# Sixteen heads of graph attention as one run on one core: sums over all edges per head, rows split four heads ahead

## The diff under test

One block holds all 16 heads. For each head TensorE first sums over all edges (the three parts beside each other, 99 columns, from all 16 source tiles into 16 node tiles), then multiplies with the masks. VectorE adds the three parts when it takes those sums out of PSUM. The split rows are kept for two groups of four heads; the rows of the first group are split ahead of the heads, those of a later group during the heads of the group before, four source tiles per head, between the masks 9 to 14. The matmuls that opened and closed banks with zeros are dropped but for one of a single column per head.

```diff
-def heads_attend(pr, c, fac, seq_dram, arow_dram, hid_dram, H, DH, g, HG, keep=None):
+def heads_attend(pr, c, fac, seq_dram, arow_dram, hid_dram, H, DH, keep):
...
+    HG = 4
+    GROUPS = H // HG
...
+    PER, PER_ALL = 7, 4
+    BANKS, BANKS_ALL = -(-NT // PER), NT // PER_ALL
+    NM = 8
+    BY_ACT = [j for j in range(NT) if j % 4 != 3]
+    raws_upto = [sum(b <= j for b in BY_ACT) for j in range(NT)]
...
+        R = pr.sb("R", [P, 2 * HG, NT, PARTS, 2, W], BF16)
+        rest = [pr.sb(f"rest{b}", [P, HG, 2, W]) for b in range(4)]
+        seq = [pr.sb(f"seq{b}", [P, HG, DH]) for b in range(4)]
         arow = [pr.sb(f"arow{u}", [P, N]) for u in range(2)]
         M = [pr.sb(f"M{m}", [P, N], BF16) for m in range(NM)]
-        S = pr.sb("S", [P, NT, 2, W])
-        q = pr.sb("q", [P, NT, W])
-        den = pr.sb("den", [P, NT, 1])
-        acc = [pr.ps(f"acc{k}", [P, per, 2, W]) for k in range(banks)]
+        S = [pr.sb(f"S{u}", [P, NT, 2, W]) for u in range(2)]
+        T, q, den = pr.sb("T", [P, NT, W]), pr.sb("q", [P, NT, W]), pr.sb("den", [P, NT, 1])
+        y = [pr.sb(f"y{u}", [P, NT, DH]) for u in range(2)]
+        acc = [pr.ps(f"acc{k}", [P, PER, 2, W]) for k in range(BANKS)]
+        acc_all = [pr.ps(f"acc_all{k}", [P, PER_ALL, PARTS, W]) for k in range(BANKS_ALL)]
+        def split_steps(mult, first, second, jobs):
+            at = {}
+            for n, pair in enumerate(jobs):
+                for v, step in enumerate((mult, first, second)):
+                    at[9 + 3 * n + v] = (step, pair)
+            return at
+        def pairs_of(h):
+            g, hh = h // HG + 1, h % HG
+            return [[(g, 4 * hh + v) for v in pair] for pair in ((0, 1), (2, 3))] if g < GROUPS else []
...
+            for j in range(4):
+                load_seq(0, j)
+            load_arow(0)
+            load_arow(1)
+            load_next(0, range(4, NT))
+            load_next(1, range(4))
+            for h in range(H):
+                g, hh = h // HG, h % HG
+                sp.wait_ge(mask_done, NT * (h + 1))
+                if h + 2 < H:
+                    load_arow(h + 2)
+                if hh < HG - 1 and g + 1 < GROUPS:
+                    load_next(g + 1, range(4 * hh + 4, 4 * hh + 8))
+                elif g + 2 < GROUPS:
+                    load_next(g + 2, range(4))
+                sp.wait_ge(y_done, h + 1)
+                sp.dma_start(hid_dram.rearrange("(t p) n -> p t n", p=P)[:, :, cols(h, DH)], y[h % 2][:]) \
+                    .then_inc(hid_stored[h % 2], 16)
             for u in range(2):
+                sp.wait_ge(hid_stored[u], 16 * (H // 2))
+        @block.scalar
+        def _(act):
+            def cast(g, j, p):
+                b, n = j % 4, 4 * g + j // 4
+                act.wait_ge(rest_done[b], 4 * n + 2 + p)
+                if g >= 2:
+                    act.wait_ge(mask_used, NT * HG * (g - 1))
+                nc.scalar.copy(R[:, HG * (g % 2):HG * (g % 2 + 1), j, p].rearrange("p h v w -> p h (v w)"),
+                               rest[b][:].rearrange("p h v w -> p h (v w)")).then_inc(cast_done[b], 1)
+            def raw(h, j):
+                n = NT * h + j
+                if n >= NM:
+                    act.wait_ge(mask_used, n - NM + 1)
+                nc.scalar.activation(M[j % NM][:], arow[h % 2][:], ACT.Relu, bias=fac[:, 5, j, h:h + 1], scale=STEEP) \
+                    .then_inc(raw_done, 1)
+            def copy_sums(h):
+                if h >= 2:
+                    act.wait_ge(y_done, h - 1)
+                for k in range(BANKS):
+                    n = min(PER, NT - k * PER)
+                    act.wait_ge(sums_done, BANKS * h + k + 1)
+                    nc.scalar.copy(S[h % 2][:, k * PER:k * PER + n], acc[k][:, 0:n]).then_inc(sums_read, 1)
+            act.sem_inc(sums_read, BANKS)
+            for four in range(NT // 4):
+                for p in range(2):
+                    for b in range(4):
+                        cast(0, 4 * four + b, p)
+            for h in range(H):
+                act.wait_ge(a_loaded[h % 2], 16 * (h // 2) + 16)
+                steps = split_steps(None, 0, 1, pairs_of(h))
+                for j in range(NT):
+                    if j in steps and steps[j][0] is not None:
+                        for g, t in steps[j][1]:
+                            cast(g, t, steps[j][0])
+                    if j in BY_ACT:
+                        raw(h, j)
+                    if j == 5 and h:
+                        copy_sums(h - 1)
+            copy_sums(H - 1)
         @block.vector
         def _(dve):
+            def weigh(g, j):
+                b, n = j % 4, 4 * g + j // 4
+                dve.wait_ge(seq_loaded[b], 16 * n + 16)
+                if n:
+                    dve.wait_ge(rest_done[b], 4 * n)
+                factor = fac[:, 0:2, j, g * HG:(g + 1) * HG].rearrange("p v h -> p h v").unsqueeze(3)
+                nc.vector.tensor_tensor(rest[b][:, :, :, 0:DH], seq[b][:].unsqueeze(2).broadcast_to([P, HG, 2, DH]),
+                                        factor.broadcast_to([P, HG, 2, DH]), ALU.mult).then_inc(rest_done[b], 1)
+                nc.vector.tensor_copy(rest[b][:, :, :, DH:W], factor).then_inc(rest_done[b], 1)
+            def part(g, j, p):
+                return R[:, HG * (g % 2):HG * (g % 2 + 1), j, p].rearrange("p h v w -> p h (v w)")
+            def take_high(g, j):
+                b, n = j % 4, 4 * g + j // 4
+                dve.wait_ge(cast_done[b], 2 * n + 1)
+                wide = rest[b][:].rearrange("p h v w -> p h (v w)")
+                nc.vector.tensor_tensor(wide, wide, part(g, j, 0), ALU.subtract).then_inc(rest_done[b], 1)
+            def take_middle(g, j):
+                b, n = j % 4, 4 * g + j // 4
+                dve.wait_ge(cast_done[b], 2 * n + 2)
+                nc.vector.tensor_tensor(part(g, j, 2), rest[b][:].rearrange("p h v w -> p h (v w)"), part(g, j, 1),
+                                        ALU.subtract).then_inc(rest_done[b], 1)
+            def mask(h, j):
+                if j in BY_ACT:
+                    dve.wait_ge(raw_done, len(BY_ACT) * h + raws_upto[j])
+                    ins = nc.vector.tensor_tensor(M[j % NM][:], M[j % NM][:], adjT[:, j, :], ALU.min)
+                else:
+                    n = NT * h + j
+                    if n >= NM:
+                        dve.wait_ge(mask_used, n - NM + 1)
+                    ins = nc.vector.scalar_tensor_tensor(out=M[j % NM][:], in0=arow[h % 2][:], scalar=fac[:, 4, j, h:h + 1],
+                                                         in1=adjT[:, j, :], op0=ALU.is_gt, op1=ALU.mult)
+                ins.then_inc(mask_done, 1)
+            def sums_of_all(h):
+                for k in range(BANKS_ALL):
+                    dve.wait_ge(all_done, BANKS_ALL * h + k + 1)
+                    nc.vector.tensor_reduce(T[:, k * PER_ALL:(k + 1) * PER_ALL], acc_all[k][:].rearrange("p t q w -> p t w q"),
+                                            AX.X, ALU.add).then_inc(all_read, 1)
             def mix(h):
...
+            dve.sem_inc(all_read, BANKS_ALL)
+            for four in range(NT // 4):
+                for step in (weigh, take_high, take_middle):
+                    for b in range(4):
+                        step(0, 4 * four + b)
+            for h in range(H):
+                dve.wait_ge(a_loaded[h % 2], 16 * (h // 2) + 16)
+                steps = split_steps(weigh, take_high, take_middle, pairs_of(h))
+                for j in range(NT):
+                    if j == 8:
+                        if h:
+                            mix(h - 1)
+                        sums_of_all(h)
+                    mask(h, j)
+                    if j in steps:
+                        for g, t in steps[j][1]:
+                            steps[j][0](g, t)
+            mix(H - 1)
         @block.tensor
         def _(pe):
+            def all_edges(i, u, hh, h):
+                for j in range(NT):
+                    pe.wait_ge(rest_done[j % 4], 32 * i + (16 * u + 4 * (j // 4) + 4))
+                    for t in range(NT):
+                        k = t // PER_ALL
+                        if j == 0 and t % PER_ALL == 0:
+                            pe.wait_ge(all_read, BANKS_ALL * h + (k + 1))
+                        ins = nc.tensor.matmul(acc_all[k][:, t % PER_ALL], adjT[:, j, cols(t, P)],
+                                               R[:, bass.ds(HG * u + hh, 1), j, :, 1, :].rearrange("p h q w -> p (h q) w"),
+                                               start=(j == 0 and t % PER_ALL == 0), stop=(j == NT - 1 and t % PER_ALL == PER_ALL - 1),
+                                               skip_group_check=True)
+                        if j == NT - 1 and t % PER_ALL == PER_ALL - 1:
+                            ins.then_inc(all_done, 1)
+            def masked(u, hh, h):
+                for j in range(NT):
+                    pe.wait_ge(mask_done, NT * h + (j + 1))
```

(176 more changed lines are left out.)

## What the kernel has to compute

```python
seq = (x @ W_seq).reshape(N, H, DH)                 # N 2048, H 16, DH 32
score1 = jnp.einsum('nhd,d->hn', seq, a1)
score2 = jnp.einsum('nhd,d->hn', seq, a2)
scores = leaky_relu(score1[:, :, None] + score2[:, None, :], 0.2)
scores = scores + (1.0 - adj)[None, :, :] * MASK_VAL
attn = jax.nn.softmax(scores, axis=-1)
hidden = jnp.einsum('hij,jhd->ihd', attn, seq).reshape(N, D_IN)
```

## Where the time went without the edit

| | |
|---|---|
| median of three runs | 3755.41 us |
| profiled execution: its time, its span | 3756.53 us, 3754.8 us |
| TensorE / VectorE / ScalarE busy | 86% / 65% / 40% of the span |
| first and last start of a product over all edges, line 572 | 142.6 and 577.9 us |
| last start of a product with a mask, line 700 | 802.4 us |
| first group: split and sums over all edges; heads | 142.6 to 240 us; 242.3 to 466.8 us |
| first rows loaded, first group (line 515) | 135.1 us |
| mixing of one head on VectorE, lines 670 to 679 | 281.2 to 285.2 us |
| products with zeros and waits between the products of two heads, second group | about 2 us |

### One profiled run, no edit

How to read it: one execution, slowest core, us unless ns; L and a number is a source line. 1 busy time by engine, 2 the same in 40 slices (tenths; PEclk the granted TensorE clock), 3 DMA queues, 4 the chain that set the end, 5 groups by cost and what they waited for, 6 DMA issues and landing times. The chain is left out here.

```text
span 3754.8 us, 69880 instructions
## 1 busy us (share of the span) xinstructions
PE 3211.6 (86%) x27728; PEld 2186.6 (58%) x27728; DVE 2446.1 (65%) x3456; ACT 1488.7 (40%) x2024; POOL 498.6 (13%) x602
## 2 busy tenths in 40 slices
PE   8789988979967999978689976729949979899999
PEld 5579868964446444437455743419838847544444
DVE  7439937964459877319999992849979933233333
ACT  4439737855532343232232211256656633111111
POOL 0010000001225011006212220301101100000000
PEclk9899999989988999999899988869979989999999
DMA  7134101123244000024323210820010041111210
GB/s 275 41 112 146 31 25 51 53 93 128 103 155 139 17 17 23 17 73 138 138 76 104 96 56 17 319 68 18 23 51 20 20 143 62 70 51 66 71 59 31
DMA packets 164198, 299.87 MB, mean 80 GB/s; under 512 B 65864, under 2 KB 91336, under 8 KB 156744
## 3 DMA queue, kind: packets, MB, share of 16 engines
q1 hardware_dynamic: 137296, 210.08, 17.1%
q0 software_dynamic: 26768, 88.10, 6.0%
HBM read 200.42 MB, written 96.67 MB: 79 GB/s over the span
## 5 line engine op out<-in xcount | busy, mean ns | idle before, releaser
L1528 PE MATMUL o<-Xa,WT 128*128 128x512 f32 x1024 | 445.8, 593 | 0.0
L700 PE MATMUL acc<-R,M 128*128 x12288 | 397.5, 194 | 19.5 <-DVE M L650 16.3
L700 PEld LDWEIGHTS acc<-R,M 128*128 128x128 bf16 x12288 | 387.8, 98 | 32.7 <-issue 28.0
L1685 DVE SCALAR_TENSOR_TENSOR below<-E,th 128x2048 bf16<-128x2048 f32 x160 | 386.3, 2470 | 1.4
L912 PE MATMUL acc<-R,above 128*128 x2048 | 365.3, 249 | 25.4 <-DVE under L868 25.0
L1552 PE MATMUL zps<-XW,edges 128*128 128x256 bf16 x3072 | 344.3, 276 | 48.0 <-issue 19.3
L716 ACT ACTIVATE M<-arow,fac 128x2048 bf16<-128x2048 f32 x192 | 365.5, 2000 | 9.6 <-DMA arow<-arow_dram 9.6
L912 PE MATMUL acc<-R,under 128*128 x2048 | 364.5, 249 | 0.0
L1552 PEld LDWEIGHTS zps<-XW,edges 128*128 128x128 bf16 x3072 | 302.8, 99 | 92.6 <-issue 48.8
L1528 PEld LDWEIGHTS o<-Xa,WT 128*128 128x128 f32 x1024 | 193.5, 191 | 240.0 <-issue 240.0
L852 ACT ACTIVATE above<-arow,fac 128x1024 bf16<-128x1024 f32 x256 | 278.0, 1140 | 137.7 <-PE acc L912 127.8
(11 more groups left out here) (346 smaller groups left out, 4911.0 us busy)
## 6 DMA issues: line engine op xcount, KB each, us to landing
edges<-tiles_dram SPq DMA_DIRECT2D x64, 512.0 KB, 3.7
arow<-arow_dram SPq DMA_DIRECT2D x24, 1024.0 KB, 4.8
raw<-in_adj SPq DMA_DIRECT2D x16, 1024.0 KB, 6.6
a<-in_adj SPq DMA_DIRECT2D x16, 1024.0 KB, 6.6
XW<-parts SPq DMA_DIRECT2D x16, 768.0 KB, 8.0
x<-in_x SPq DMA_DIRECT2D x32, 256.0 KB, 5.9
seq_dram<-seq POOLq DMA_DIRECT2D x32, 256.0 KB, 4.3
seq<-seq_dram SPq DMA_DIRECT2D x64, 128.0 KB, 2.2
```

The lines of the kernel that those rows point to most:

```text
L700: ins = nc.tensor.matmul(acc[t // per][:, t % per].rearrange("p v w -> p (v w)"), M[m][:, t * P:(t + 1) * P], R[:, bass.ds(j, 1), p, cols( ...
L1528: ins = nc.tensor.matmul(o[:], WT[u % 2][:, j, :], Xa[:, j, :], start=(j == 0), stop=(j == NT - 1))
L1685: ins = nc.vector.scalar_tensor_tensor(out=junk[u], in0=Ev[:, u, :], scalar=th[:, u:u + 1], in1=Ev[:, u, :], op0=ALU.is_ge, op1=ALU.mult, ...
```

## Expected

VectorE, coupled to ScalarE, was to bound split heads: head 0 ends near 217 us, eleven at 46 reach 723, four at TensorE's 36 reach 868 against 803, 65 us slower. Forecast 3820 us, range 3796 to 3845.

## Measured

New time over old: 1.0287, so slower.

The changed kernel takes 3861.5 us (median of four runs, 3860.24 to 3866.31) against 3754.45 us before it: a ratio of 1.0287, with a 95% interval of 1.0269 to 1.0305. It is 107 us slower. The prediction had the side and too little of the size, 3820 us, and its range ended at 3845.

The account below looks back on a forecast made before the run.

Parts of the forecast that it names:

- ScalarE's order: ScalarE's casts stand ahead of raw masks 10, 13 and 14: VectorE some 2.7 us idle, three times a head.
- the step between the two groups, the second fill and the zeros: What leaves in the heads: one bridge between groups, one pipeline fill and 2 us of zeros per head.
- TensorE's own work a head, 36 us: TensorE per head: sums over all edges 11.6 us at 45 ns a product, masked products 24 us; 36 in all.
- the last four heads: Heads without splits run at TensorE's 36 us each and end near 868 us, against 803 before.
- VectorE's cycle of 46 us a head: VectorE in heads with splitting: 37 us of work plus idle times behind ScalarE's casts, beyond TensorE's 36.
- The splitting: VectorE in heads 0 to 11: four tiles split at 0.68 + 0.7 + 0.7 us, 8 us a head.
- the three waits: VectorE waits for ScalarE's second cast 0.6 us, mask 1.9 us and handovers: some 2.7 us each.
- The fill of the first head: First split fills 33 us before any mask; masks begin near 176 us, head 0 ends near 217.
- the way to the faster side: Casts do not hold up raw masks, heads run at 36 to 37 us: about 3718 us; chance of faster 0.08.

## Looking back

### Why the prediction was right in its side and wrong in its size

**The main cause.** The change made TensorE's code for one head a loop body of 1025 products with their weight loads. Jumping back over it, or over both copies of it, leaves TensorE idle for 3.6 to 7.6 us, thirteen times, 71.8 us in all. The granted clock of the sums behind such a pause is 0.81 to 0.90, so that they take 13.6 us on average and not 11.9. The prediction had no term for this. With TensorE's heads written out, and so with constants in place of the computed addresses of the split rows, the kernel took 3761.5 us, 100 us less than the 3861.5 of the change. With the loops and the computed addresses kept but the body cut to 646 products it took 3789.1 us, and only the one jump over 1292 products was still dear, at 4.9 us. The instruction queue q8 goes with it: that kernel brought in 86 packets on it against 222, none of them during two heads whose jumps were free, and two at the dear jump.

The page "Runtime: NRT & Kernel Launch" of the Trainium skill, section "Instruction fetch mechanics", gives TensorE an instruction memory of 128 KiB or 2048 instructions, refilled in blocks of 16 KiB or 256 instructions, and says that a taken branch to a target outside the current window of two pages waits until the target page has been fetched. The runs agree with the 2048, without fixing it: a body of 1025 products is over that with the weight loads, one of 646 is some 1300. They do not agree with a window of two pages, since those 1300 are about five pages and their jump was free, without a packet brought in; here the measurement decides.

**The second cause: ScalarE's order.** The prediction said that VectorE would stand idle three times a head, because ScalarE's casts of the split rows come ahead of the raw masks that VectorE needs next. That was right: the trace shows 2.38 us at each of three masks a head, where 2.7 had been reckoned. With the raw mask put ahead of the casts, and no other edit, the kernel took 3790.8 us, 71 us less than the 3861.5 of the change. With the raw mask ahead of the casts and TensorE's heads written out as well it took 3698.4 us, 57 us faster than the kernel before at 0.9853 of its time. The two causes overlap a little: together they are worth 163 us, one by one 100 and 71. What the change was able to save, the step between the two groups, the second fill and the zeros, is in those 57 us; the prediction had put it at about 37, 3718 against 3755.

**TensorE's own work a head, 36 us: right as work, wrong as time.** The estimate of 45 ns for a product of 99 columns was 46 (11.9 us for 256), and the masked products were 24 us as before; with both of these edits the kernel runs a head in 36.1 us. But the prediction took the sum of the products for TensorE's time. This is the step that failed: nothing in the sum stood for the passage from one head to the next, where the runs showed 71.8 us of pauses and some 22 us of slower sums. For the last four heads, which have no splitting in them, it had 36 us, and they took 40.7 (743.7 to 906.5 us, by four).

**VectorE's cycle of 46 us a head: too long.** With TensorE's heads written out, a head with splitting lasts 41.1 us, 41.4 on average. Two terms were too large. The splitting was priced at 0.7 us a step, by rows of the kernel before, which works on eight heads at once; the change splits four, half as wide, and a step takes about 0.4, so that the splitting of a head is 4.4 us and not 8. And the three waits were 2.4 and not 2.7 us. Over eleven heads the 4.6 us come to 50.

**The fill of the first head: right in kind, too long.** The masks were to begin near 176 us and the first head to end near 217; they began at 167.0 and it ended at 207.3. Splitting all sixteen tiles was priced at 33 us; at half the width its work is about 18 us. VectorE also waited 10.9 us for loads of rows in between, for which the prediction had no term.

**So two errors ran against each other.** Without the jumps the kernel takes 3762 us, and the prediction of 3820 would have been 58 too high. The jumps that it left out add 100. The miss of 41 us is the difference, so the forecast came closer than its parts deserved. And the way to the faster side that it named, the heads running at TensorE's pace of 36 to 37 us with about 3718 us in all, needed more than casts that hold nothing up: with that alone the kernel was still slower than before, at 3790.8 us.

### What to carry to other kernels

Count the instructions between the start of a loop and its jump back, the weight loads too. Unrolling inside a loop can cost more than it saves: either the body stays short (here a jump over 646 products was free, one over 1025 was not, and an outermost loop's jump over 924 was not either) or the loop is written out altogether. When an engine works for two pipelines at once, look at which of its consumers waits for the operation that stands behind: a swap of two blocks of ScalarE's work, with all work unchanged, was worth 71 us. And take the price of an operation from a row of the width it will have, not of the width it had.

### What the runs showed of the hardware

- A stream of instructions without jumps is no limit at 31 ns a product: with the heads written out, 191 packets and 3.13 MB of instructions were brought in, and idle time that no semaphore ends came to 1.3 us over the sixteen heads. With the raw masks also put ahead of the casts, at 36.1 us a head, it came to 10.2 us.
- A jump back over one head's 1025 products costs 3.6 to 7.4 us, and the outermost loop's jump over 2050 products 7.6, over 1292 products 4.9 and over 924 products 5.1 us. A jump over the 646 products of one head shows no gap. Whether the outermost jump over 924 is dear for its length alone, no run separates, so where between 646 and 1025 products the limit lies stays open.
- A product of 99 columns whose stationary tile has a computed address took 139 ns at a granted clock of 0.50. With a fixed address it took 89 ns at 0.50 and 46 ns at 1.00. Computed addresses of the moving operand, three for each 48 masked products, cost nothing that can be seen: the median record of a masked product is 193 ns with them and with constants.
- A pause of 3.6 to 7.6 us is followed by 256 products at a granted clock of 0.81 to 0.90 on average; they lose 1.7 us by it on average (13.6 against 11.9 us).
